# A two-layer graph convolution: DVE's node loads, the second layer's bias, the clears of the sums and the branch code rearranged

**Trace summary.** How to read it: one execution, slowest core, us unless ns; L and a number is a source line. 1 busy time by engine, 2 the same in 40 slices (tenths; PEclk the granted TensorE clock), 3 DMA queues, 4 the chain that set the end, 5 groups by cost and what they waited for, 6 DMA issues and landing times.

```text
span 807.6 us, 22915 instructions
## 1 busy us (share of the span) xinstructions
PE 720.7 (89%) x5841; PEld 692.6 (86%) x5841; DVE 667.2 (83%) x1025; ACT 591.5 (73%) x1923; POOL 593.6 (74%) x631
## 2 busy tenths in 40 slices
PE   0489889999999999999979999999889989989896
PEld 0479888889999999999968999899889989989885
DVE  7868888889889889889548888888888888888881
ACT  8788676777877877878467777777777777777661
POOL 7777777677777777777747777777777777777773
PEclk9999999999999999999989999999999999999998
DMA  7422223223233223223222222222222222222221
GB/s 237 128 54 74 72 77 84 62 77 84 72 79 81 73 77 85 73 75 84 76 61 57 57 62 59 59 62 62 60 61 60 58 59 65 60 58 62 59 60 46
DMA packets 50810, 58.82 MB, mean 73 GB/s; under 512 B 14076, under 2 KB 39664, under 8 KB 50672
## 3 DMA queue, kind: packets, MB, share of 16 engines
q0 software_dynamic: 19968, 40.93, 19.8%
q1 hardware_dynamic: 28512, 15.60, 6.6%
q10 hardware_dynamic: 2192, 0.73, 0.4%
HBM read 46.08 MB, written 4.84 MB: 63 GB/s over the span
## 4 chain that ended last, share of the span: by engine, by line
PE 32%; issue 18%; DVE 16%; POOL 15%; SPq 6%; DMA 3%; ACT 3%; DVEq 3%; ACTq 2%; POOLq 0%
POOL gathered L401 15%; PE gather_ps L1021 13%; DVE source_onehot L746 10%; PE window_ps L976 8%; PE edge_ps L1021 5%; SPq L300 4%; DMA gathered<-rows,slot_index 3%; DVEq L717 2%; PE block_ps L1076 2%; DVE sums L728 2%; PE other_block_ps L1036 2%; SPq L303 1%; ACT select L520 1%; ACT select L512 1%; ACTq L300 1%
## 5 line engine op out<-in xcount | busy, mean ns | idle before, releaser
L401 POOL DMA_INDIRECT gathered<-rows,slot_index x608 | 575.2, 946 | 198.7 <-issue 172.3
L746 DVE TENSOR_TENSOR source_onehot<-other_block_ps,constants_sb 128x1664 fp32r<-128x1664 f32 (+1 forms) x276 | 497.5, 1817 | 38.3 <-PE other_block_ps L1036 22.4
L520 ACT ACTIVATE select<-select,weight,minus_weight 128x96 f32<-128x96 f32 x766 | 301.4, 457 | 86.0 <-issue 60.5
L1021 PE MATMUL gather_ps<-parts,source_onehot 128*128 128x256 f32 x2300 | 304.2, 285 | 8.6 <-DVE source_onehot L746 8.6
L1021 PEld LDWEIGHTS gather_ps<-parts,source_onehot 128*128 128x128 f32 x2300 | 278.9, 188 | 9.9 <-DVE source_onehot L746 9.9
L512 ACT ACTIVATE select<-constants_sb,key 128x96 f32<-128x96 f32 x766 | 226.5, 364 | 16.7 <-issue 16.7
L976 PE MATMUL window_ps<-select,gathered 128*128 128x96 f32 x1492 | 199.3, 276 | 20.0 <-DMA gathered<-rows,slot_index 13.7
L976 PEld LDWEIGHTS window_ps<-select,gathered 128*128 128x128 f32 x1492 | 184.6, 193 | 26.6 <-issue 12.1
L1021 PE MATMUL edge_ps<-parts,source_onehot 128*128 128x256 f32 x1150 | 157.2, 288 | 7.0 <-DVE parts L765 2.7
L1021 PEld LDWEIGHTS edge_ps<-parts,source_onehot 128*128 128x128 f32 x1150 | 142.1, 190 | 14.3 <-DVE source_onehot L746 10.3
L728 DVE TENSOR_TENSOR sums<-sums,window_ps 128x96 f32 x392 | 98.2, 251 | 63.0 <-DVE sums L728 31.3
(11 more groups left out here) (94 smaller groups left out, 231.2 us busy)
## 6 DMA issues: line engine op xcount, KB each, us to landing
rowwise_rows<-rows SPq DMA_DIRECT2D x1536, 0.5 KB
act_rows<-rows ACTq DMA_DIRECT2D x1024, 0.5 KB
gathered<-rows,slot_index POOLq DMA_INDIRECT x608, 2.6
sums<-zeros SPq DMA_DIRECT2D x24, 256.0 KB
x_sb<-x_blocks SPq DMA_DIRECT2D x5, 320.0 KB, 5.6
rows<-h_rows SPq DMA_DIRECT2D x5, 320.0 KB, 2.8
rows<-h_rows SPq DMA_DIRECT2D x24, 64.0 KB
out_rows<-h_rows SPq DMA_DIRECT2D x24, 64.0 KB
```

The lines of the kernel that those rows point to most:

```text
L401: nc.gpsimd.indirect_dma_start(out=gathered[:, s, k, :], out_offset=None, in_=rows[l], in_offset=bass.IndirectOffsetOnAxis(ap=slot_index[: ...
L520: last = nc.scalar.activation(select[:, s, k, :], select[:, s, k, :], ACT.Relu, bias=weight[:, ds(g * GROUP + k, 1)], scale=minus_weight[: ...
L746: nc.vector.tensor_tensor(source_onehot[:, blocks, :], sources_ps[:, None, k * P:(k + 1) * P].to_broadcast([P, count, P]), node_id[:, bloc ...
L1021: last = nc.tensor.matmul(gather_ps[q // len(HALVES)][:, 0:PARTS * F], source_onehot[:, b, :], parts[l][:, b, :, :].rearrange("p q f -> p ...
```

**Starting point.**

| | before |
|---|---|
| median of 3 runs | 811.25 us (809.01 to 812.83) |
| the profiled execution's own time | 809.4 us |
| its span | 807.6 us |
| PE busy | 720.7 us (89%) |
| DVE busy | 667.2 us (83%) |
| ACT busy | 591.5 us (73%) |
| POOL (GpSimd) busy | 593.6 us (74%) |
| gathers by GpSimd, `gathered<-rows,slot_index` | x608, 575.2 us busy, mean 946 ns, 198.7 us idle before them |
| most bytes moved in a fortieth of the span | 237 GB/s (the first) |
| DMA over the span | 58.82 MB, mean 73 GB/s |

**Computes.**

```python
def rgcn(h, W, root, bias):
    xj = h[src]                                   # [E, 128], a gather of rows
    m = 0
    for r in range(4):
        m = m + (edge_type == r)[:, None] * (xj @ W[r])
    m = m * ew[:, None]
    return segment_sum(m, dst, num_segments=N) + h @ root + bias

h = maximum(layernorm(x), 0)
h = relu(rgcn(h, W1, root1, b1))
h = rgcn(h, W2, root2, b2)
return x + h
```

**Patch.**

- **DVE's node offsets.** Before, each group loaded one number that held two node offsets and took it apart by division. Now the eight offsets of a lap are loaded at once, from the unpacked table, late in the lap before.
- **The second layer's bias on x.** It is added in the second layer, one block a lap, not in the first.
- **Edge regularity.** The six steps go to every second lap from 8 to 18, not to laps 3 to 8.
- **Clears of the sums.** One transfer for four blocks (1 MB) behind every fourth block, not one for each block (256 KB).
- **Between the layers.** PE spreads the second layer's first sources ahead of the branch, DVE builds the first one-hot piece there, and ACT writes the source columns earlier; the filler transposes there (24 and 12) go away, and 12 are put ahead of the last window's sums in both layers.
- **The branch.** PE's general path is a loop over blocks, not unrolled; SP reads the flag before it waits for its last stores; PE's branch inside the first piece goes.
- **Row indices on ACT.** They are loaded ahead of a group's wait, not between its row fetches.

The rowwise laps are listed for each layer, with the same laps and the same 32 rows a lap as before.

```diff
-ROWWISE_LAPS = (4, 8, 12, 16, 20, 24)
-ROWWISE_PER_LAP = 32
+ROWWISE_LAPS = ((4, 8, 12, 16, 20, 24), (4, 8, 12, 16, 20, 24))
+ROWWISE_PER_LAP = (32, 32)
+CLEARED_BLOCKS = 4
 ACT_ROW_LAPS = (8, 13, 18, 24)
 ACT_ROWS_FROM = 2
+ACT_ROWS_PER_GROUP = 6
...
+        def flag_value(eng):
+
+            eng.wait_ge(flag_ready, 1)
+            return eng.value_load(irregular_flag[0:1, 0:1], min_val=0, max_val=1)
+
         def if_irregular(eng):
 
-            eng.wait_ge(flag_ready, 1)
-            return eng.If(eng.value_load(irregular_flag[0:1, 0:1], min_val=0, max_val=1) != 0)
+            return eng.If(flag_value(eng) != 0)
...
+        def clears_so_far(b):
+
+            return (b + 1) // CLEARED_BLOCKS
...
-                if fin is regular_finish[0]:
-
-                    sp.dma_start(sums_of[:, :, ds(b * P, P)], zeros[:, :].rearrange("p (r n) -> p r n", r=R)
+                if fin is regular_finish[0] and (b + 1) % CLEARED_BLOCKS == 0:
+
+                    first = b + 1 - CLEARED_BLOCKS
+                    sp.dma_start(sums_of[:, :, first * P:(b + 1) * P],
+                                 zeros[:, None, 0:CLEARED_BLOCKS * P].to_broadcast([P, R, CLEARED_BLOCKS * P])
                                  ).then_inc(fin["sums_released"], 16)
 
             def store(l, fin):
                 made, goes = (h_rows[1], rows[1]) if l == 0 else (out_sb, out_rows)
                 if fin is regular_finish[l]:
-                    gather_rowwise(l, 0, 2 * ROWWISE_PER_LAP)
+                    gather_rowwise(l, 0, 2 * ROWWISE_PER_LAP[l])
                     for b in range(LAST):
-                        gather_rowwise(l, (b + 2) * ROWWISE_PER_LAP, ROWWISE_PER_LAP)
+                        gather_rowwise(l, (b + 2) * ROWWISE_PER_LAP[l], ROWWISE_PER_LAP[l])
                         store_block(l, fin, b)
                 else:
                     with sp.Fori(0, LAST) as b:
                         store_block(l, fin, b)
                 sp.wait_ge(fin["staged"], BLOCKS)
                 sp.dma_start(goes[LAST * P:N_NODES, :], made[0:LAST_NODES, LAST * F:]).then_inc(fin["stored"], 16)
+                flag = flag_value(sp) if fin is regular_finish[l] else None
                 sp.wait_ge(fin["stored"], 16 * BLOCKS)
+                return flag
 
             sp.wait_ge(row_starts_ready, 2)
             sp.wait_ge(rows_stored, 16 * CHUNKS)
             sp.wait_ge(zeros_ready, 1)
             for l in range(2):
-                store(l, regular_finish[l])
-                with if_irregular(sp):
+                flag = store(l, regular_finish[l])
+                with sp.If(flag != 0):
...
+            def load_starts(l, lap):
+
+                if lap >= ACT_ROWS_FROM and loaded[l] < P * len(ACT_ROW_LAPS) and len(starts) < ACT_ROWS_PER_GROUP:
+                    starts.extend(row_starts(mybir.EngineType.Activation, act_row_index, loaded[l] // P, loaded[l] % P,
+                                             INDEX_RUN))
+                    loaded[l] += INDEX_RUN
...
-                    if not starts:
-                        starts.extend(row_starts(mybir.EngineType.Activation, act_row_index, i, p, INDEX_RUN))
...
             def replace_index(l, g, s):
 
+                load_starts(l, g // SLOTS)
...
                     act.wait_ge(windows_summed[0], GROUPS)
+                    place_cols(1, 0)
                     for s in range(SLOTS):
                         place_index(1, s, s)
...
-                pair = base_sb[:, :].rearrange("p (g j) -> p g j", j=PER)
-                link(nc.vector.scalar_tensor_tensor(out=first_nodes[:, :], in0=pair[:, :, 1], scalar=float(NODE_UNIT),
-                                                    in1=pair[:, :, 0], op0=ALU.mult, op1=ALU.add))
...
             def edge_regularity(lap):
 
-                if lap == 3:
+                if lap == 8:
                     link(nc.vector.scalar_tensor_tensor(out=column[:, :], in0=dst_sb[:, :], scalar=float(R),
                                                         in1=type_sb[:, :], op0=ALU.mult, op1=ALU.add))
-                elif lap == 4:
+                elif lap == 10:
                     link(nc.vector.tensor_scalar(regular[:, :], inside[:, :], 0.0, None, ALU.is_ge))
-                elif lap == 5:
+                elif lap == 12:
                     link(nc.vector.scalar_tensor_tensor(out=inside[:, :], in0=inside[:, :],
                                                         scalar=float(NODES_IN_WINDOW), in1=regular[:, :],
                                                         op0=ALU.is_lt, op1=ALU.mult))
-                elif lap == 6:
+                elif lap == 14:
                     dve.wait_ge(last_constants_loaded, 16)
                     link(nc.vector.tensor_tensor(regular[:, :], dst_sb[:, :], finished_below[:, :], ALU.is_ge))
-                elif lap == 7:
+                elif lap == 16:
                     link(nc.vector.tensor_tensor(regular[:, :], regular[:, :], inside[:, :], ALU.mult))
-                elif lap == 8:
+                elif lap == 18:
                     link(nc.vector.tensor_reduce(out=least_regular[:, :], in_=regular[:, :], axis=AX.X, op=ALU.min))
                     nc.vector.tensor_scalar(irregular[:, :], least_regular[:, :], -1.0, 1.0, ALU.mult, ALU.add
                                             ).then_inc(irregular_ready, 1)
 
-            def bias_own_rows(b):
-
-                nc.vector.tensor_tensor(x_sb[:, b * F:(b + 1) * F], x_sb[:, b * F:(b + 1) * F], b_sb[1][:, :], ALU.add
-                                        ).then_inc(x_biased, 1)
-
-            def window_cols(g):
-                both = dve.value_load(first_nodes[0:1, ds(g, 1)], min_val=0, max_val=NODE_UNIT * N_NODES - 1)
-                return [both % NODE_UNIT, both // NODE_UNIT]
-
-            def add_window(l, g, s, j, cols):
+            def bias_own_rows(blocks):
+
+                own = x_sb[:, blocks.start * F:blocks.stop * F].rearrange("p (b f) -> p b f", f=F)
+                nc.vector.tensor_tensor(own, own, b_sb[1][:, None, :].to_broadcast([P, blocks.stop - blocks.start, F]),
+                                        ALU.add).then_inc(x_biased, 1)
+
+            def window_cols(lap):
+
+                windows = slice(lap * SLOTS * PER, min((lap + 1) * SLOTS, GROUPS) * PER)
+                _, firsts = nc.values_load_multi_w_load_instructions(
+                    base_sb[0:1, windows], engines=[mybir.EngineType.DVE], min_val=0, max_val=N_NODES - 1,
+                    skip_runtime_bounds_check_because="the first edge's destination node, a row of the result")
+                return list(firsts)
+
+            def add_window(l, g, s, j):
                 if j == 0:
 
                     dve.wait_ge(windows_summed[l], g + 1)
                 if not is_static(g) or g * PER + j > 0:
 
                     dve.wait_ge(window_added[l], g * PER + j)
-                its_sums = sums_of[:, :, ds(cols[j], NODES_IN_WINDOW)]
+                its_sums = sums_of[:, :, ds(firsts[g * PER + j - firsts_from[0]], NODES_IN_WINDOW)]
                 nc.vector.tensor_tensor(its_sums, its_sums, window_ps[s % 2][:, j * COLS:(j + 1) * COLS]
                                         .rearrange("p (r n) -> p r n", r=R), ALU.add).then_inc(window_added[l], 1)
 
-            def add_windows(l, g, s, cols):
+            def add_windows(l, g, s):
                 for j in range(PER):
-                    add_window(l, g, s, j, cols)
+                    add_window(l, g, s, j)
+
+            firsts, firsts_from = [], [0]
+
+            def next_firsts(lap):
+                firsts[:] = firsts[-2:] + window_cols(lap) if lap > 0 else window_cols(lap)
+                firsts_from[0] = lap * SLOTS * PER - (PER if lap > 0 else 0)
...
                 if l == 1:
+                    if is_static(b):
+                        dve.wait_ge(x_biased, min(b + 2, LAPS))
                     nc.vector.tensor_tensor(out_sb[:, ds(b * F, F)], product[:, 0:F], x_sb[:, ds(b * F, F)], ALU.add
                                             ).then_inc(fin["staged"], 1)
...
-                if MATMUL_FROM[l] == 0:
-                    for q in range(PIECES - 1):
+                    for q in range(1, PIECES - 1):
                         build_piece(l, 0, q)
-                if l == 1:
-
-                    dve.wait_ge(regular_finish[0]["sums_released"], 16 * LAST)
+                    dve.wait_ge(params_loaded, 96)
+
+                    dve.wait_ge(regular_finish[0]["sums_released"], 16 * clears_so_far(LAST - 1))
                     dve.wait_ge(last_sums_cleared, 1)
-                    dve.wait_ge(x_biased, BLOCKS)
...
                     g = lap * SLOTS
                     last = is_static(lap) and lap == LAPS - 1
-                    cols = window_cols(g)
                     join(lap, 1)
-                    add_windows(l, g, 0, cols)
+                    add_windows(l, g, 0)
                     first_split(g)
-                    cols = window_cols(g + 1)
```

(108 more changed lines are left out.)

**Effect.** Change in run time: -0.53%.

The kernel after takes 806.66 us (806.22 to 807.74, 4 runs), the kernel before 811.35 us (809.01 to 812.83, 4 runs): ratio 0.9947, 95% interval 0.9921 to 0.9973, about 4.7 us less.

A forecast was written before the change was run, and what follows sets the result against it. The prediction took GpSimd's gathers to set the pace, with only its waits to win: -3.5 us there, +2 us between the layers, fillers and flag load about cancelling, sum -1.5 to -2. It forecast 809.5 us, between 804.0 and 815.0 us.

The forecast's parts named there:

- GpSimd sets the pace, and DVE's and PE's busy shares mislead: Both layers: GpSimd issues a gather every 1.25 us, 608 unchanged; DVE's shorter second-layer laps are worth nothing, only GpSimd's waiting counts.
- The waits between 120 and 170 us: First layer: GpSimd's slot-index waits exceed usual issue by 3.4 us, nearly all there; lighter DVE laps counted as -3.5 us.
- The last clear ahead of the last store, +2 us: Between the layers: 0.79 MB more at 237 GB/s takes 3.3 us, some two thirds delaying the store GpSimd awaits: +2 us.
- Fillers cost half a microsecond, the early flag gives as much: Fillers ahead of each layer's last windows may cost half a microsecond; the earlier flag load gives about as much at the end.
- The way to end slower, large clears that hold up gathers: Each 1 MB clear delays gathers, six times 2 us, without recovering the 3.4 us: 818 us; chance of slower 0.15.
- The sum: Whole kernel: the terms together give -1.5 to -2 us, so 809.5 us.

**Why the prediction was right, and where it was not.**

**The main cause.** In the kernel before, six laps of the first layer in a row held a step of the regularity check with a wait for its own result, and behind that wait DVE's register arithmetic (node numbers loaded and divided four times a lap) was exposed. These laps took 16.6 to 17.4 us while GpSimd, which sets the pace of the whole kernel, needs about 15.7: PE summed its groups late, ACT then wrote the slot's next indices late, and GpSimd waited for them (17.2 us in 45 waits before, 9.1 in 30 after). The change ended this twice over: it bundles the loads, without division, once a lap, and it spreads the steps over every second lap. With the bundled loads as the only change the kernel took 805.41 us against 810.49. In the changed kernel, the old loads put back alone gave 807.7 us and the old place of the steps alone 807.3, near the 806.66 of the whole change; with loads, bias and steps all put back it took 810.89 us, the time of the kernel before.

**GpSimd sets the pace, and DVE's and PE's busy shares mislead: right.** The prediction said that only GpSimd's waits can be won, and that shorter laps of DVE are worth nothing in the second layer. After the change PE is busy there for 45.3 of 50 us, not 48.0 (450 to 500 us), and GpSimd makes the same 41 gathers; from its first to its last gather the second layer took 384.6 us before and 384.7 after.

**The waits between 120 and 170 us: right in place and mechanism, undersized and not split.** The prediction counted 3.5 us, the waits for the slot index alone. The profiles show the first layer's last gather 4.65 us earlier, and putting all three of DVE's parts (loads, bias, steps) back cost 4.2 us (806.66 to 810.89): about 0.9 us of longer gaps had been counted under issue as well (172.3 us in 562 gaps, at 0.305 us each 171.4). It named steps, bias and loads side by side. The runs show that loads and steps make the long laps together: with the old loads back alone a lap with a step took 16.6 us and one without 15.1 us, with the steps back alone all but one of theirs took 15.4 us, and these two kernels took 807.7 and 807.3 us. The Trainium skill, page "Perfetto Trace Analysis", section Sequencer Loop, says that the sequencer pushes an engine's instruction into a queue and starts executing a control instruction itself. That agrees with the chain of waits in the kernel with the old loads back: pieces of 0.19 to 0.30 us of sequencer work stood between the step and the next one-hot, and DVE was idle there for 0.98 us.

**The last clear ahead of the last store, +2 us: right, by two errors that cancel.** From the last store to the second layer's first gather it took 4.10 us with a clear of 256 KB ahead of the store and 6.29 us with one of 1 MB; in the changed kernel with clears of 256 KB again it took 4.25 us, and that kernel took 805.13 us. The prediction let the 0.79 MB more move at 237 GB/s, 3.3 us, and only two thirds of that delay the store. While such a clear ran in the kernel after, the DMA engines moved 361 GB/s; at that rate 0.79 MB take 2.2 us (an estimate from these figures), so the store was delayed by all of it. The Trainium skill, page "DMA: Bandwidth & Descriptors", section "Two DMAs through the same engine are not ordered", says that within one queue of one DMA engine descriptors start in order. The trace fits it, as the second layer could start only 2.2 us later behind the large clear; it can't tell this order from a mere sharing of the DMA engines.

**Fillers cost half a microsecond, the early flag gives as much: right for the first layer, wrong for the end.** The fillers ahead of the last window (12 idle transposes on PE) went with a longer way from the last gather to the last store in the first layer: it took 6.1 us in the kernel before and 5.8 us there with bundled loads, both without fillers, and 6.4 to 6.6 us in the five kernels that have them and a part of the change put back. At the end of the kernel it went the other way. From the last gather's start, in the kernel before and in the kernel after,

```profile
796.97 0.94 POOL L401 DMA_INDIRECT gathered<-rows,slot_index  x1 [0.30 <-issue]
```

```profile
796.49 0.94 POOL L415 DMA_INDIRECT gathered<-rows,slot_index  x1 [0.30 <-issue]
```

to the end of the span it took 10.6 us before and 9.4 us after; the other kernel without fillers took 11.3 us, and the five others with them 9.4 to 9.6. The windows of the last product, first of the kernel before and then of the kernel after (span, busy us by engine, clock, DMA):

```profile
802.00:803.70 1.70, 1.70 (x8) 1.40 (x8) 0.29 (x1) 0.00 (x0) 0.00 (x0) 0.62 0.17 48
```

```profile
800.70:801.90 1.20, 1.15 (x9) 0.95 (x8) 0.31 (x2) 0.00 (x0) 0.00 (x0) 1.00 0.00 0
```

Before, PE had waited for the last gather, its granted clock fell to 0.62 in this window (1.2 GHz for most of it), and the eight matmuls took 1.7 us; with the fillers in that wait it stayed at 1.00 (2.4 GHz), and they took 1.16 us. This is about half of the 1.2 us. The rest goes with the last gather, which landed 3.6 and 3.4 us after its start in the two kernels without fillers and 2.7 to 2.8 us in the six with them; why is not shown, and no run took out the fillers alone. The flag load gave nothing that shows: the last store's issue stands 3.5 us before the end of the span before and 3.7 us after.

**The way to end slower, large clears that hold up gathers: it happened, and cost little.** At the fifth clear of the kernel after, PE waited 3.0 us for a gather. The chain of waits has its time from start to landing, and the window beside it what the DMA engines moved:

```profile
351.28 5.58 DMA gathered<-rows,slot_index
```

```profile
352.00:355.00 3.00, 2.11 (x19) 1.91 (x17) 2.10 (x3) 2.24 (x8) 2.11 (x3) 1.00 1.01 361
```

The DMA engines were fully busy with 361 GB/s. Clears of 256 KB hold gathers up as well, by less: beside them gathers on the chain took 4.3 us in the changed kernel with small clears and 4.2 and 4.8 us in the kernel before with bundled loads. GpSimd kept its rate, and PE had slack now; in this execution PE was late at the layer's end (7.9 us from the last gather to the last store, not 6.4 to 6.6), and with small clears the kernel was 1.5 us faster in all. The 818 us that the prediction gave for this case doesn't follow from its own terms: six delays of 2 us on 811.3 us make 823.

**The sum.** The prediction came to -1.5 to -2 us and 809.5 us; the kernel changed by -4.7 us, to 806.66. That this lies within the forecast of 804 to 815 us owes much to the width of that range. The terms that were off are GpSimd's waits (3.5 forecast, 4.2 to 4.65 measured) and the end of the kernel (nothing forecast, 1.2 us in the profile). They don't close the sum: between the two profiles the first layer's gathers give -4.65 us, the change of layers +4.04 (2.2 behind the last store, 1.85 ahead of it), the second layer +0.1 and the end -1.2, which makes the 1.7 us between the two profiled executions. With 6.5 us from last gather to last store, as in the five kernels with a part put back, it would be about -3.1. The remaining 1.6 us stay open: the median of the kernel before lies 2 us above its profiled execution (809.0 to 812.8 us, against 806.2 to 807.7 after), and no trace shows where that time goes.

**What to carry to other kernels.**

Look for the engine whose gaps are all of the same small size: it sets the pace, and work taken from busier engines counts only where it has a longer gap. Keep register arithmetic away from the places where an engine waits for its own result, or load the registers of a whole lap at once. A large transfer is not free because nobody waits for it: keep it small where it stands ahead of a store that somebody waits for, which gave 1.5 us here; to issue it behind that store was not tried.

**What the runs showed of the hardware that was not expected.**

- A DVE step of 0.56 us with a wait for its own result cost a lap 1.52 us where four loads with division stood in the lap, and 0.5 us where eight plain loads stood at its end.
- While a clear of 1 MB within the chip ran, the DMA engines moved 361 GB/s, and a gather that was under way took 5.58 us from its start to its landing; beside clears of 256 KB the gathers that PE waited for took 4.2 to 4.8 us.
- In six kernels with twelve idle transposes ahead of the last window the end, from the last gather's start, took 9.4 to 9.6 us; in two without them 10.6 and 11.3 us. About half of the difference of 1.2 us between the kernels before and after is PE's clock, which stayed at 1.00 where it fell to 0.62.
